# The 32x32 triangular inverses of a gated delta rule built from 4x4 ones in one step, in a new order of work

### What is the reference?

```python
def step(state, inp):                       # one token, per head; key 128, two values of 128 per key head
    q_t, k_t, v_t, b_t, d_t = inp
    Sk = jnp.einsum('bhi,bhipj->bhpj', k_t, state)
    delta = (v_t - Sk) * b_t[..., None]
    upd = jnp.einsum('bhi,bhpj->bhipj', k_t, delta)
    state = state * d_t[:, :, None, :, None] + upd
    o = jnp.einsum('bhi,bhipj->bhpj', q_t, state)
    return (state, o)
...
out = _rmsnorm(out, norm_w).reshape(Bn, Tn, NV * DV)
out = out * jax.nn.silu(z)
y = out @ W_out.T
...
x = L0_attn_x
xn = _layernorm(x, axis=-1)
s = _L0_attn_ref(xn, ...)                   # the recurrence above, 16 key heads, 32 value heads
g = _silu(_L0_ffn_ref(xn, ...))
x = x + s * g                               # x is 4 x 1024 x 256
```

### What was edited?

The small levels fall from eight to six. Levels 0 and 1 make the 4x4 inverses as before. With D the diagonal 4x4 blocks and U their inverses, level 2 (EDGE) forms the part of the product above the 4x4 diagonal, H, masked with the sign turned. Since H is nilpotent with H^8 = 0, the inverse of the 32x32 block is (I + H)(I + H^2)(I + H^4) applied to U. Level 3 (POW2) and level 4 (POW4) multiply H and U, which lie side by side in one tile hu, by the same weights: one matmul of 64 columns gives the next power and the term to add to U. Level 5 (LAST) gives the last term. Copies of powers are ScalarE's, transpositions and additions VectorE's, and the result u_c is now transposed into t_c at the end. The order of steps is a new list.

```diff
--- before.py
+++ after.py
@@ -38,7 +38,8 @@
 BLK = 32
 BLKS = P // BLK
 SMALL = 5
-LVUSES = 2 * (SMALL - 1) + 4
+EDGE, POW2, POW4, LAST = range(2, 6)
+LVUSES = 10
 W5, TU5, W6, U6 = range(LVUSES - 4, LVUSES)
 BUSES = 3 + 2 * CPS
 MLP = 2048
@@ -60,17 +61,17 @@
 
 
     return [
-        (("z",), 0), (("split", 1), 2), (("lv", 11), 0), (("tap", V0_, 0), 1), (("lv", 0), 1), (("b1", 0), 0),
-        (("qk", 0), 1), (("lv", 1), 1), (("b2", 0), 0), (("vtr", 0), 1), (("b3", 0), 0), (("tap", V1_, 1), 1),
-        (("lv", 2), 1), (("b1", 1), 0), (("load",), 2), (("split", 3), 2), (("tap", K_, 2), 2), (("tap", K_, 1), 2),
-        (("lv", 3), 1), (("zsplit",), 1), (("qk", 1), 1), (("b2", 1), 0), (("proj", V0_), 2), (("b3", 1), 0),
-        (("decay",), 2), (("lv", 4), 1), (("tap", K_, 0), 2), (("b1", 2), 0), (("tap", V1_, 0), 1), (("lv", 5), 1),
-        (("b2", 2), 0), (("vtr", 1), 1), (("tap", V0_, 2), 2), (("b3", 2), 0), (("lv", 6), 1), (("tap", V0_, 1), 2),
-        (("b1", 3), 0), (("lv", 7), 1), (("place",), 1), (("b2", 3), 0), (("b3", 3), 0), (("proj", V1_), 2),
-        (("lv", 8), 1), (("stats",), 2), (("on",), 0), (("ktr",), 2), (("proj", Q_), 2), (("lv", 9), 1),
-        (("kdec",), 1), (("proj", K_), 3), (("oT",), 0), (("tap", Q_, 2), 2), (("tap", Q_, 1), 2), (("lv", 10), 1),
-        (("split", 2), 3), (("tap", Q_, 0), 2), (("kback",), 2), (("tap", V1_, 2), 2), (("y",), 0), (("wo",), 1),
-        (("split", 0), 4), (("exp", 0), 2), (("kk", 0), 2), (("exp", 1), 2), (("kk", 1), 2), (("compact",), 2),
+        (("kk", 1), 1), (("compact",), 1), (("exp", 1), 1), (("z",), 0), (("qk", 0), 1), (("lv", 9), 0),
+        (("lv", 0), 1), (("stats",), 1), (("b1", 0), 0), (("tap", K_, 2), 2), (("split", 2), 2),
+        (("tap", V1_, 2), 1), (("lv", 1), 1), (("b2", 0), 0), (("zsplit",), 1), (("vtr", 0), 1), (("b3", 0), 0),
+        (("lv", 2), 1), (("b1", 1), 0), (("tap", K_, 1), 2), (("tap", V1_, 1), 1), (("qk", 1), 1), (("lv", 3), 1),
+        (("split", 1), 2), (("split", 3), 2), (("decay",), 2), (("b2", 1), 0), (("proj", V0_), 2), (("b3", 1), 0),
+        (("b1", 2), 0), (("tap", V1_, 0), 1), (("place",), 1), (("lv", 4), 1), (("b2", 2), 0), (("b3", 2), 0),
+        (("tap", V0_, 2), 2), (("b1", 3), 0), (("tap", K_, 0), 2), (("lv", 5), 1), (("b2", 3), 0), (("vtr", 1), 1),
+        (("b3", 3), 0), (("lv", 6), 1), (("on",), 0), (("split", 0), 3), (("ktr",), 2), (("proj", V1_), 2),
+        (("proj", Q_), 2), (("load",), 2), (("lv", 7), 1), (("kdec",), 1), (("oT",), 0), (("tap", Q_, 2), 2),
+        (("proj", K_), 3), (("tap", Q_, 1), 2), (("kback",), 2), (("tap", Q_, 0), 2), (("tap", V0_, 1), 2),
+        (("lv", 8), 1), (("tap", V0_, 0), 2), (("exp", 0), 2), (("y",), 0), (("kk", 0), 2), (("wo",), 1),
     ]
 
 
@@ -575,7 +576,8 @@
         qk = [sb(f"qk{f}", [P, UNITS, P]) for f in range(2)]
         off_c = sb("off_c", [P, UNITS, BLK])
         t_c = sb("t_c", [P, UNITS, BLK])
-        u_c = sb("u_c", [P, UNITS, BLK])
+        hu = sb("hu", [P, 2, UNITS, BLK])
+        h_c, u_c = hu[:, 0, :, :], hu[:, 1, :, :]
         w_c = sb("w_c", [P, UNITS, BLK])
         t_half = sb("t_half", [P, UNITS, P // 2])
         w_half = sb("w_half", [P, UNITS, P // 2])
@@ -615,6 +617,7 @@
         g_in, bias_in, st_in, gsel = (sem(n) for n in ("g_in", "bias_in", "st_in", "gsel"))
         exp_done, off_done = sems("exp_done", 2), sem("off_done")
         cut_done, u0_done, prep_done, u_last = (sem(n) for n in ("cut_done", "u0_done", "prep_done", "u_last"))
+        u_four, h_masked, h_raised = sem("u_four"), sem("h_masked"), sems("h_raised", 2)
         lv_full, lv_free = sems("lv_full", LVUSES), sems("lv_free", LVUSES)
         inv_placed, half_placed, half_done = (sem(n) for n in ("inv_placed", "half_placed", "half_done"))
         z_full, th_done, sz_done = sems("z_full", 2), sems("th_done", 2), sem("sz_done")
@@ -638,6 +641,9 @@
 
         def compact(n):
             return bank(n)[:, 0:UNITS * BLK].rearrange("q (u t) -> q u t", u=UNITS)
+
+        def power(n):
+            return bank(n)[:].rearrange("q (k u t) -> q k u t", k=2, u=UNITS)
 
         def conv_out(f, x):
             return kq[f][:, :, 1, :] if x == Q_ else conv[:, {K_: 0, V0_: 1, V1_: 2}[x], :]
@@ -804,8 +810,9 @@
                         wait(pool, u_last, at.done())
                         wait(pool, dl_full, at.done(2, CPS))
                         pool.tensor_tensor(inv[f][:].rearrange("q u (k t) -> q u k t", k=BLKS),
-                                           bc(u_c[:], 2, [P, UNITS, BLKS, BLK]),
+                                           bc(u_c, 2, [P, UNITS, BLKS, BLK]),
                                            bc(where[:], 1, [P, UNITS, BLKS, BLK]), ALU.mult).then_inc(inv_placed, 1)
+                        wait(pool, lv_free[LAST], at.done())
                         wait(pool, lv_full[W6], at.done(1))
                         pool.tensor_tensor(t_half[:].rearrange("q u (k t) -> q u k t", k=2),
                                            bc(t_c[:], 2, [P, UNITS, 2, BLK]),
@@ -864,9 +871,21 @@
                         pe.sem_inc(passed[2], 1)
                     to = compact(n)
                     for u in range(UNITS):
-                        if small(n) and n % 2 == 0:
+                        if n == 0:
                             for blk in BLOCK:
                                 mm = pe.matmul(to[blk, u, :], off_c[blk, u, :], t_c[blk, u, :],
+                                               start=True, stop=True)
+                        elif n == EDGE:
+                            for blk in BLOCK:
+                                mm = pe.matmul(to[blk, u, :], t_c[blk, u, :], off_c[blk, u, :],
+                                               start=True, stop=True)
+                        elif n in (POW2, POW4):
+                            for blk in BLOCK:
+                                mm = pe.matmul(power(n)[blk, :, u, :], w_c[blk, u, :], hu[blk, :, u, :],
+                                               start=True, stop=True)
+                        elif n == LAST:
+                            for blk in BLOCK:
+                                mm = pe.matmul(to[blk, u, :], w_c[blk, u, :], u_c[blk, u, :],
                                                start=True, stop=True)
                         elif small(n):
                             for blk in BLOCK:
@@ -996,9 +1015,9 @@
                 act.sem_inc(halo_done, 4 * BEFORE)
                 act.sem_inc(osq_done, CPS * BEFORE)
                 for s in (*pj_free, ksq_done, kq_done, *val_done, *exp_done, *th_done, *oin_done, *delta_done,
-                          half_done):
+                          *h_raised, half_done):
                     act.sem_inc(s, BEFORE)
-                for n in (1, 3, 5, 7, TU5, U6):
+                for n in (1, TU5, U6):
                     act.sem_inc(lv_free[n], BEFORE)
                 act.wait_ge(masked0, 4)
 
@@ -1060,9 +1079,12 @@
                         ins.then_inc(exp_done[s[1]], 1)
                     elif s[0] == "lv":
                         n = s[1]
-                        if small(n) and n % 2:
+                        if n == 1:
                             wait(act, lv_full[n], at.done())
                             act.activation(t_c[:], compact(n), ACT.Copy).then_inc(lv_free[n], 1)
+                        elif n in (POW2, POW4):
+                            wait(act, lv_full[n], at.done())
+                            act.activation(h_c, power(n)[:, 0, :, :], ACT.Copy).then_inc(h_raised[n - POW2], 1)
                         elif n == TU5:
                             wait(act, lv_full[n], at.done())
                             wait(act, half_placed, at.done())
@@ -1114,10 +1136,10 @@
             def _(dve):
                 for s in (*conv_step, off_done):
                     dve.sem_inc(s, 2 * BEFORE)
-                for s in (*conv_done, key_done, *qk_done, cut_done, u0_done, prep_done, u_last, sz_done, s_zero,
+                for s in (*conv_done, key_done, *qk_done, cut_done, u0_done, prep_done, u_four, h_masked, u_last, sz_done, s_zero,
                           *rhs_done, *s_done, *o_done, on_done, og_done, *y_done):
                     dve.sem_inc(s, BEFORE)
-                for n in (0, 2, 4, 6, W5, W6):
+                for n in (0, EDGE, POW2, POW4, LAST, W5, W6):
                     dve.sem_inc(lv_free[n], BEFORE)
                 dve.wait_ge(const_in, 64)
                 dve.wait_ge(masked0, 4)
@@ -1181,22 +1203,36 @@
                                                     bc(mask[blk, SMALL + 1, :], 1, [BLK, UNITS, BLK]), ALU.add)
                         ins.then_inc(cut_done, 1)
                         wait(dve, cut_done, at.done())
-                        dve.tensor_tensor(u_c[:], off_c[:], bc(mask[:, SMALL, :], 1, [P, UNITS, BLK]), ALU.mult)\
+                        dve.tensor_tensor(u_c, off_c[:], bc(mask[:, SMALL, :], 1, [P, UNITS, BLK]), ALU.mult)\
                            .then_inc(u0_done, 1)
```

(31 more changed lines are left out.)

### What did one profiled run look like?

How to read it: one execution, slowest core, us unless ns; L and a number is a source line. 1 busy time by engine, 2 the same in 40 slices (tenths; PEclk the granted TensorE clock), 3 DMA queues, 4 the chain that set the end, 5 groups by cost and what they waited for, 6 DMA issues and landing times. The chain is left out here.

```text
span 6045.4 us, 237362 instructions
## 1 busy us (share of the span) xinstructions
PE 5430.7 (90%) x100930; PEld 4204.0 (70%) x100930; DVE 4292.6 (71%) x8494; ACT 3087.5 (51%) x9389; POOL 1346.5 (22%) x1047
## 2 busy tenths in 40 slices
PE   4199979999999999999999999999999999999995
PEld 1188767777777777777777777777777777777774
DVE  6733347777777777777777777777777777777775
ACT  2133335555555555555555555555555555555553
POOL 0000012222222222222222222222222222222221
PEclk7599989999999999999999999999999999999997
DMA  1100000000000000000000100000000000000002
GB/s 36 59 7 7 10 29 14 24 17 17 25 14 24 17 25 16 22 17 25 17 24 14 25 17 24 14 24 17 17 24 14 24 17 24 17 21 17 24 17 94
DMA packets 198592, 135.68 MB, mean 22 GB/s; under 512 B 46656, under 2 KB 180544, under 8 KB 197056
## 3 DMA queue, kind: packets, MB, share of 16 engines
q1 hardware_dynamic: 195328, 116.01, 7.1%
q10 hardware_dynamic: 2176, 4.19, 0.2%
HBM read 108.63 MB, written 11.53 MB: 20 GB/s over the span
## 5 line engine op out<-in xcount | busy, mean ns | idle before, releaser
L792 POOL TENSOR_SCALAR_AFFINE_SELECT decay<-decay 128x1024 f32<-128x1024 f32 x130 | 147.6, 1135 | 3422.6 <-DMA decay<-g_rows 3422.6
L1144 DVE SCALAR_TENSOR_TENSOR conv<-raw,cw,conv 128x512 f32<-128x512 f32 x1167 | 903.8, 775 | 5.8 <-ACT conv L1034 1.2
L1243 DVE SCALAR_TENSOR_TENSOR state<-state,st,SC 128x128 f32<-128x128 f32 x1024 | 309.8, 344 | 449.9 <-PE SC L970 448.5
L1107 ACT ACTIVATE o_squares<-o 128x128 f32<-128x128 f32 x1024 | 308.4, 302 | 527.2 <-DVE o L1249 526.9
L1090 ACT ACTIVATE o_in<-SC,st 128x128 f32<-128x128 f32 x1024 | 319.6, 363 | 450.6 <-PE SC L952 450.6
L873 PEld LDWEIGHTS LV<-w_c,u_c 32*32 32x32 f32 x33024 | 344.8, 106 | 230.4 <-issue 227.0
L989 PE MATMUL SC<-o,wo 128*128 128x512 f32 x1024 | 473.2, 605 | 7.8 <-DVE o L1260 5.0
L846 PE MATMUL PJ<-xhi,w_hi 128*128 128x512 f32 x1042 | 459.4, 441 | 20.7 <-DVE w_lo L1129 20.7
L1082 ACT ACTIVATE sz<-SC 128x512 f32<-128x512 f32 x256 | 152.9, 597 | 619.0 <-PE SC L846 619.0
L873 PE MATMUL LV<-w_c,u_c 32*32 32x32 f32 x33024 | 412.2, 195 | 47.7 <-issue 44.5
L869 PE MATMUL LV<-t_c,off_c 32*32 32x32 f32 x33024 | 398.3, 194 | 34.3 <-issue 30.1
(11 more groups left out here) (170 smaller groups left out, 13090.3 us busy)
## 6 DMA issues: line engine op xcount, KB each, us to landing
decay<-g_rows SPq DMA_DIRECT2D x260, 256.0 KB, 4.3
w_raw<-in_w_kqv SPq DMA_DIRECT2D x17, 512.0 KB, 4.1
z_raw<-in_w_z SPq DMA_DIRECT2D x17, 256.0 KB, 3.4
wo<-in_w_out SPq DMA_DIRECT2D x17, 256.0 KB, 2.8
ffn_gate<-fg SPq DMA_DIRECT2D x8, 512.0 KB, 3.1
xb<-in_xT SPq DMA_DIRECT2D x8, 512.0 KB, 4.4
gb<-ffn_gate SPq DMA_DIRECT2D x8, 512.0 KB, 6.3
out<-gb ACTq DMA_DIRECT2D x8, 512.0 KB, 6.2
```

Of the source, the lines that this page charges most:

```text
L1107: ins = act.activation(o_squares[:, p, :], o[:, 2 * c + p, :], ACT.Square, accum_out=osq[:, 2 * c + p:2 * c + p + 1])
L1144: dve.scalar_tensor_tensor(out=conv_out(f, x), in0=frm, scalar=cw[:, x, tap:tap + 1], in1=conv_out(f, x), op0=ALU.mult, op1=ALU.add)\
L1243: ins = dve.scalar_tensor_tensor(out=state[:, p, :], in0=state[:, p, :], scalar=st[f][:, EGC, 2 * c + p:2 * c + p + 1], in1=SC[0][:, p * P ...
```

### How fast was the old version?

| what | us |
|---|---|
| median of 3 runs | 6088.39 (6081.25 to 6091.28) |
| the profiled execution, its own time | 6047.52 |
| its span in the profile | 6045.4 |
| TensorE busy | 5430.7 (90%) |
| TensorE weight loads | 4204.0 (70%) |
| VectorE busy | 4292.6 (71%) |
| ScalarE busy | 3087.5 (51%) |
| GpSimd busy | 1346.5 (22%) |

### What was predicted before the run?

The prediction took TensorE to bound the kernel, busy 1881.65 of 2000 us. Its terms summed to -0.25 us a span, taken as -0.3: over 128 spans -38 us on 6088.39, giving 6050 us, range 5970 to 6108.

### What happened to the run time?

Change in run time: -0.98%.

| | before | changed |
|---|---|---|
| median, us | 6084.82 (4 runs) | 6026.86 (4 runs) |
| ratio, 95% interval | | 0.9902 (0.9885 to 0.9919) |
| span of the profiled execution, us | 6045.4 | 6023.2 |

The change makes the kernel 58 us faster, 0.45 us for each of the 128 spans. In the steady part, from 1000 to 5800 us, a span takes 39.82 us before and 39.60 us after, from the first product of y (the output projection) to that of the next span. ("Span" with a number of us a span is always one of the 128 stages of 512 tokens.)

A forecast was written before the change was run, and what follows sets the result against it.

The forecast's parts named there:

- two levels gone, two of the others wider: TensorE's small levels, per span: two of eight removed, -1.6 us; two remaining ones stream 64 columns, +0.64 us.
- b3 to b1 with nothing between, twice: In the second and third chunk no level fills this gap; TensorE idles about 0.38 us each, +0.76 us a span.
- waits for o_in and rhs: The wider levels fill part of these TensorE waits, together 16.1 us over 50 spans: -0.15 us a span.
- masked level's transposition outlasting b1: The masked level's added transposition, 441 ns, lasts longer than b1: +0.1 us a span.
- idle time put down to issue: Fewer instructions may give back some of 31 us idle before the levels; sum taken from -0.25 to -0.3 us.
- Width of the levels: Two levels stream 64 columns, estimated 70 ns a set against 50: 16 x 20 ns more, twice, +0.64 us.
- The way named for the other side: Longer chains leave TensorE waiting before the fourth to sixth level, 0.4 us a span, about 6105 us; slower 0.20.

### Why the prediction had the direction and half of the terms

The prediction was 6050 us (range 5970 to 6108), 38 us less than before, with 0.70 for faster. The kernel took 6026.86 us against 6084.82, ratio 0.9902 (0.9885 to 0.9919): faster by 58 us, inside the range. The direction rests on a mechanism that held, two levels fewer for TensorE. That the sum came near is in part luck: two terms that it missed, of opposite sign, half cancelled.

**The main cause.** The gain comes from the levels, not from the new order. The six new levels put into the old order of steps made the kernel 1.36% faster than before (0.9864, interval 0.9842 to 0.9886); the eight old levels put into the new order made it 1.25% slower (1.0125, interval 1.0102 to 1.0149). What the levels give is TensorE time: from 2000 to 4000 us the small levels held TensorE for 6.28 us a span before and 5.30 after, and its idle time with no shown cause fell from 40.1 to 10.7 us, together 1.57 us a span. As much is given back. Two waits between b3 (the update of state and output) and the next chunk's b1 (the product with the state) cost 0.50. Another 1.10 come from the new order, which brings TensorE to the transposes of o too early in each span (55.9 us over 51 spans): GpSimd makes the powers that scale o only after it has placed the blocks of the inverse. What is left of the trace's gain are smaller waits for o_in, rhs and sz and before y, 0.24 together, to which the new order contributes.

Term by term, us a span, from the traces (51 spans in 2000 us after, 50.25 before; rhs and o_in are what VectorE and ScalarE make of b1's product, sz the gate of the output):

| term | predicted | found |
|---|---|---|
| two levels gone, two of the others wider | -1.6 + 0.64 | -0.98 |
| b3 to b1 with nothing between, twice | +0.76 | +0.50 |
| waits for o_in and rhs | -0.15 | 0.32 to 0.17: -0.15 |
| masked level's transposition outlasting b1 | +0.1 | 0 |
| idle time put down to issue | -0.05 | 0.80 to 0.21: -0.59 |
| wait before the transposes of o | not seen | +1.10 |
| sum | -0.3 | -0.12 |

Two small waits (for sz, and before y) fell by 0.09 us together; with them the sum is -0.21, and the two traces differ by 0.17 us a span over the whole, 0.22 in the steady part. A higher granted clock may have a share in this: before had 30.7 us at 1.2 GHz where after had none, worth at most 0.12 us a span by an estimate from their length. The timed executions differ by more, 0.45 us a span, because the profiled execution of before (6047.52 us) was faster than its timed ones (6081 to 6091). Where that came from is open. The same kernel took 6058.02 us in median on one chip, with executions down to 6046.63, and 6077.83 on another, so the trace may be from another chip than the times; that is not shown.

**Width of the levels.** The prediction charged the wider columns of two levels, 64 in place of 32, with 0.64 us a span. Its estimate of 70 ns for a set of four products of 64 columns was right: 71 ns, against 48 to 50 ns for 32 columns. But to count this as time was too much. With the two levels narrowed to 32 columns these held TensorE 0.70 us a span less, and the kernel gained only about 0.33% (0.9869, 0.9850 to 0.9887, against 0.9902), 20 us, 0.16 us a span. Both levels stand between b1 and b2 (the product with the inverse), where TensorE would else wait for rhs and o_in; those waits grew from 8.8 to 16.8 us in 2000 us, and the one before the transposes from 55.9 to 65.1. The Trainium skill, in TensorEngine Tiling (Array Packing), section Instruction Overhead, says that a matmul has an overhead of about 60 cycles and that one column costs as much as 60; by that, 64 columns would cost nearly what 32 do. The traces differ for float32: 17.7 ns a record against 12.3 in the same place, so the measured numbers stand.

**b3 to b1.** The prediction expected TensorE to wait for the new state wherever no level stands between b3 and the next b1. The mechanism was right, the size 0.38 us where 0.25 was measured, 102 times alike. It set the 1.35 us from b3's first product to the end of the state's two updates against products of about 1.05 us, but in the timeline that it read these products end at 3018.56, 1.16 us after their start at 3017.40. The difference with the 0.05 us that b1 starts after the updates is 0.24 us. In the changed kernel it is the same in both places: 1.36 us with products of 1.16, and 1.24 with products of 1.05.

**Issue.** The prediction took almost nothing, 0.05 us a span, for TensorE's idle time with no shown cause; it fell by 0.59. It goes mainly with the number of instructions and in part with the order: 40.1 us in 2000 us with eight levels in the old order, 29.1 with eight in the new, 10.2 with six in the old, 10.7 with six in the new. The kernel before has 100930 matmuls, the changed one 84414, and the main instruction queue loads 801 blocks of 16384 bytes before (13.12 MB) and 669 after (10.96 MB). These blocks tell where the stalls come from: of the 54 stalls from 2000 to 4000 us before, 47, with 38.3 of the 40.1 us, end 1.1 to 1.9 us after such a block has landed, and so do all 24 after; of moments taken at random only 13% and 10% lie there. So these stalls are, with hardly a doubt, waits for instructions. The tie is weakest with six levels in the old order (11 of 18 stalls, 8.5 of 10.3 us), and no run changed the loading of instructions alone.

**The transposes of o.** This is the step that failed. The prediction went through the chunk loop for places where a level had been taken out, and not through the rest of the round, where the new order moves the transposes ahead of the projection of K. Between b3 of the last chunk and the transposes stood two projections, a transposition, two levels and the third projection; the third, 1.5 us, was gone. Before, TensorE was ready 7.21 us after b3's first product and the scaling of o had ended after 6.91, a reserve of 0.3 us; in the changed kernel TensorE is ready after 5.76 and the scaling ends after 6.81 (medians). The scaling could not come sooner: squares, powers on GpSimd, scaling on VectorE make a chain, and GpSimd was busy until 1.2 us after the squares were ready. This was shown directly: with GpSimd placing half of the units, 1270 ns in place of 2356, the scaling ended after 5.89 us, the wait fell from 55.9 to 10.2 us in 2000 us and the kernel to 0.9701 (0.9682 to 0.9719) of before, 2.0% below the change as made. So the wait is on the path that sets the end, at nearly its full size: 0.9 us a span less waiting, 0.95 us a span less time.

**The way named for the other side** was that the longer chain of copy, transposition and addition would make TensorE wait before levels 3 to 5, and so make the kernel slower, at about 6105 us (0.4 us more a span on 6050 make 6101). In the changed kernel it did not wait there. With the same levels in the old order it waited 0.37 us a span before level 3, as a convolution tap of VectorE stands ahead of the masking of level 2 there, and the waits for o_in, rhs and sz were larger too (37.4 against 20.5 us in 2000 us). That is what the new order saves. The wait before level 3 hardly exists with the old levels (none in the old order, 6.1 us in the new), which is most of why the two parts together (0.9902) do better than their product, 0.9864 x 1.0125 = 0.9987; this last is argued from the waits.

### What carries over to other kernels?

When a change shortens the engine that bounds a kernel and reorders the rest, walk the whole round and not only the part around the edit: at every place where the engine takes up another engine's result, compare when it arrives with when the result is ready, before and after. Here a reserve of 0.3 us stood against 1.5 us of work moved away. An engine that was only 22% busy held the chain, since its two duties fell together, and gave TensorE a wait of 1.1 us a span. And count work that is removed by what it uncovers: 0.70 us of TensorE work that filled a wait was worth 0.16 us, and 1.1 us taken from GpSimd at the right place was worth 0.95.

### What did the runs show of the hardware?

- A VectorE instruction with both inputs in SBUF (a convolution tap) stretched from 0.74 to 1.78 us when it started while GpSimd ran a product of two SBUF tensors of 1.89 us; this was so in all 48 cases from 2000 to 4000 us when the transposes of o were moved behind the projection of K, and the whole kernel took 1.0249 (1.0221 to 1.0276) of before. The gating of o, which reads PSUM and one SBUF tensor, ran beside the same GpSimd product in the changed kernel, 100 times from 2000 to 4000 us, and took 0.74 us on average, as it did where nothing ran beside it. The Trainium skill, in SBUF — State Buffer, section Who interferes with whom, says that a DVE instruction with two SBUF inputs contends with a GpSimd instruction that reads SBUF and that the later one blocks; the trace agrees: the tap ended 0.55 us after GpSimd's product.
- Convolution taps that started during GpSimd's masking of decay, of one SBUF tensor, slowed as well, though unevenly (from 2000 to 4000 us): 46 in the changed kernel took 0.99 us on average, up to 1.49, and 31 in the kernel before 1.17, up to 1.56, where the median is 0.74.
- In the kernel with the transposes moved behind the projection of K the granted clock was 0.97 from 2000 to 4000 us (mean of the execution 0.953, against 0.975), though TensorE was idle for 170.0 us there against 159.1 in the changed kernel. It had 71 stretches at 1.2 GHz, 59 of them from the start of y, at the end of a wait of 1.3 us for the gated o. In the changed kernel a wait as long stands before the transposes of o and no such stretch follows; why stays open.
- Most of TensorE's idle time with no shown cause ended 1.1 to 1.9 us after a block of 16384 bytes of the instruction queue had landed: 38.3 of 40.1 us in the kernel before, all of it in the changed one.
- In TensorE's float32 matmuls on four 32x32 blocks side by side, 32 more columns cost 5.4 ns a record, 22 ns a set of four.
